# Graph layers on one core: the neighbour maxima of a tile move one whole step further behind its index list, with a third index buffer

## Chip, cores, metric

The kernel runs on one core of a Trainium2 chip. The metric is the device time of one launch in microseconds (us). The engines are named as the profile names them: PE (TensorE), DVE (VectorE), ACT (ScalarE), POOL (GpSimd) and SP (SyncE, which here only issues DMAs).

## What is computed

Two graph layers over 8 graphs of 2048 nodes with 256 features each. In layer 0 every node takes the elementwise maximum over the features of its first 25 neighbours; in layer 1 it attends to its neighbours.

```python
h = jnp.maximum(_layernorm(x, axis=-1), 0.0)
...
pri = -jnp.arange(N, dtype=jnp.float32)
scores = jnp.where(mask, pri, neg_inf)
vals, idx = jax.lax.top_k(scores, S)              # S = 25
feats = jax.vmap(lambda x, i: x[i])(X, idx)       # X is h
agg = feats.max(axis=2)
h = jnp.concatenate([X, agg], axis=-1)
out = jax.nn.relu(jnp.einsum('bnf,fo->bno', h, W) + b)
...
x = x + out
...
h = jnp.maximum(_layernorm(x, axis=-1), 0.0)
x = x + attention_layer(h, adj)                   # 4 heads of 64, softmax over the neighbours
```

## The kernel before, in words

The 16384 nodes are 128 **tiles** of 128 rows, 16 to a graph (NT = 16). The attention runs in 128 **units**, each 512 target rows of one head, also 16 to a graph. One loop over **steps** j (L464, L819, L970, L1115) holds both: with i = j + 1, step j works at several stages of layer 0, each on another tile, and on one unit. Each step has 16 **slots** s; within a slot every engine walks its own list in the order in which the code stands, and the engines meet only through semaphores.

The stages of layer 0, by the tile that step j works on:

- tile i: its two halves of adj come in, ACT makes a mask (L1014), PE turns it, ACT copies it out (L1024), PE packs the neighbours of each row into bytes (L900).
- tile i-1: DVE finds the first 25 neighbours (`first_neighbours`, slots 0 to 10). Its last instruction, L576 at slot 10, writes the index list into idx[k % 2] and raises idx_ok.
- POOL (L513 to L525) walks the tiles by itself. For each tile k it waits for idx_ok, then issues 25 indirect DMAs, the **gathers**, in three groups of 8, 8 and 9 into gath[0], gath[1], gath[2]. There is one buffer for each group, so before each group POOL waits on red_ok for the maxima of tile k-1 over that group (L520).
- tile i-2: DVE takes the maxima over the gathered rows (`take_max`, L585): group 0 at slots 4 and 5, group 1 at 9 and 10, group 2 at 14 and 15, half the features at a time. Before the first half it waits until the group's gathers have landed. `whole_max` (L591, L594) joins the three.
- tile i-3: PE turns features and maxima (L869, L871), multiplies with the layer's weights (L890), DVE adds the residual and normalises (L601 to L615), PE projects for layer 1 (L918, L920); the results are copied out at slot 0 of the next step.

The units start EDGES = NT + 4 steps in, behind the 16 tiles of the first graph, and stay that far behind. When a new graph's units begin, DVE and ACT build its attention values (`values`, L688, L692, L695; 16 pieces, one a slot); the three steps which that touches are called the **value steps** below, the others **plain steps**. In the first 14 steps DVE also normalises the rows of all 8 graphs into a table in HBM (`norm_quarter`, L625 to L638), a quarter graph every eight slots; the gathers read this table.

Of the kernel before, what the change touches and what calls it, by code (L numbers as in the profile page):

```python
# [19 lines left out]
ALU = mybir.AluOpType  # L20
# [34 lines left out]
FACTORS, VALUES, EDGES = NT + 2, NT + 3, NT + 4  # L55
# [40 lines left out]
def graph_layers(nc, x, adj, w0, b0, w1, a_src, a_dst, bias1, gamma1, beta1, c_ident, c_bits, c_base, c_bit, c_ofs, out):  # L96
    with ExitStack() as ctx:
# [76 lines left out]
        idx = [sb(f"idx{i}", [P, S], U32) for i in range(2)]  # L174
# [170 lines left out]
        def whole_run(block):  # L345

            @block.sync
            def _(sp):
# [115 lines left out]
                for j in STEPS:  # L464
                    i = j + 1
                    for s in range(NT):
# [14 lines left out]
                        if s == 0 and tile_at(i - 4) is not None:  # L481
                            store_projected(i - 4)
# [15 lines left out]
                        if s == 7 and tile_at(i - 3) is not None:  # L498
                            store_x1(i - 3)
# [4 lines left out]
                        if s == 12 and tile_at(i - 1) is not None:  # L504
                            load_hx(i - 1)
# [4 lines left out]
            @block.gpsimd  # L510
            def _(pool):
                pool.wait_ge(zero_out, 16)
                for k in range(NB):  # L513
                    b = k // NT
                    if k % NT == 0:
                        wait_table(pool, b)
                    pool.wait_ge(idx_ok, k + 1)
                    for g in range(NR):

                        free(pool, red_ok, 2 * ((k - 1) * NR + g + 1) if k else 0)  # L520
                        for i, s in enumerate(GROUPS[g]):
                            pool.indirect_dma_start(  # L522
                                out=gath[g][:, i, :], out_offset=None, in_=table[0:(b + 1) * ROWS],
                                in_offset=bass.IndirectOffsetOnAxis(ap=idx[k % 2][:, s:s + 1], axis=0),
                            ).then_inc(g_in[s], 16)  # L525

            @block.vector
            def _(dve):
# [5 lines left out]
                def first_neighbours(k, piece):  # L534
# [24 lines left out]
                    elif piece == 11:  # L559
                        top.done(v.tensor_tensor(cand[:].rearrange("p (s g) -> p s g", s=S), over(b8[:], 2, [P, S, GB]),  # L560
                                                 over(ofsc[:], 1, [P, S, GB]), ALU.subtract))
                    elif piece == 12:

                        top.done(v.scalar_tensor_tensor(cand[:], an[:].rearrange("p s g -> p (s g)"), 0.0,
                                                        cand[:], ALU.is_gt, ALU.mult))
                    elif piece < 20:
                        r, replace = divmod(piece - 13, 2)
                        eight = c32[:, 8 * r:8 * r + 8]
                        if replace:
                            top.done(v.match_replace(out=cand[:], in_to_replace=eight, in_values=cand[:], imm_value=0.0))  # L570
                        else:
                            free(dve, idx_ok, k)
                            top.done(v.max(eight, cand[:]))
                    else:

                        v.tensor_scalar(idx[k % 2][:], c32[:, 0:S], -1.0, float(k // NT * ROWS + N), ALU.mult, ALU.add)\  # L576
                         .then_inc(idx_ok, 1)
# [241 lines left out]
                for j in STEPS:  # L819
                    i = j + 1  # L820
                    for s in range(NT):
# [38 lines left out]
            def _(pe):  # L860
# [22 lines left out]
                def dense0(k):  # L883
# [3 lines left out]
                    free(pe, bytes_ok, min(k + 3, NB))  # L887
# [5 lines left out]
                def group_bytes(k):  # L893
# [3 lines left out]
                    free(pe, x1_ok, k - 2)  # L897
# [5 lines left out]
                def turn_h1(k):  # L903
                    pe.wait_ge(h1_ok, k + 1)
                    b = batch_at(k + 2, FACTORS)
# [64 lines left out]
                for j in STEPS:  # L970
                    i = j + 1
                    for s in range(NT):
                        if s == 1 and tile_at(i - 3) is not None:
                            turn_activations(i - 3)
                        if s == 5 and tile_at(i) is not None:
                            turn_mask(i, 0)
                        if s == 5 and tile_at(i - 3) is not None:
                            if i == 3:
                                pe.wait_ge(weight_in, 16 * 9)
                            dense0(i - 3)  # L980
# [7 lines left out]
                        if s == 13 and tile_at(i - 3) is not None:  # L988
                            turn_h1(i - 3)
                        if s == 15 and tile_at(i - 3) is not None:  # L990
                            project1(i - 3)
# [8 lines left out]
            def _(act):  # L1000
# [114 lines left out]
                for j in STEPS:  # L1115
                    i = j + 1
                    for s in range(NT):
# [11 lines left out]
                        if s == 0 and tile_at(i - 4) is not None:  # L1129
                            projected_out(i - 4)  # L1130
                        if s in (3, 7) and tile_at(i) is not None:
                            make_mask(i, s // 7)
                        if s == 3 and tile_at(i - 3) is not None:
                            activations_out(i - 3)
# [5 lines left out]
                        if s == 10 and tile_at(i - 3) is not None:  # L1140
                            root1(i - 3)
# [4 lines left out]
                        if s == 12 and tile_at(i - 3) is not None:  # L1146
                            normalise(i - 3)
                        if s == 14 and tile_at(i - 3) is not None:
                            h1_out(i - 3)
# [223 lines left out]
```

## Time and profile before

| | us |
|---|---|
| median of 3 runs | 4906.81 |
| lowest and highest | 4904.48, 4912.36 |
| the profiled execution, its own time | 4906.79 |
| its span, first to last instruction | 4904.0 |
| DVE busy | 4126.5 (84%) |
| POOL busy | 3150.8 (64%) |
| PE busy | 3446.7 (70%) |
| ACT busy | 2943.3 (60%) |

The share of busy time is an average over a fill, a long mixed part and a tail in which only units are left. A POOL row counts the time in which POOL makes the descriptors of a gather; the 0.3 us between two gathers stand as idle time that ended by "issue". Waits say who waited for whom; a timeline lists single instructions, with the idle time before them and what ended it in brackets. A row of windows gives the stretch, its length, the busy time of PE, PEld, DVE, ACT and POOL with the number of instructions, the granted PE clock, the DMA engines' busy share and GB/s.

### The profile page before, as it was taken

The page shows a single profiled execution, that of the slowest core. Times are in us where ns is not written, and L with a number is a line of the kernel's source. Part 1 is how long each engine was busy: PE and PEld are TensorE (multiplying, and loading weights), DVE is VectorE, ACT ScalarE, POOL GpSimd, SP SyncE. Part 2 cuts the span into 40 slices and gives each one's busy share as a digit, 9 for nine tenths or more (in the row PEclk, how much of TensorE's full clock was granted, in tenths as well). Part 3 has the DMA queues.
Part 4 walks back from the last instruction along what each step waited for, and adds up shares of the span by engine and source line. Part 5 has one row for each costly group of instructions (what it writes and reads, how often), then busy time and mean ns, then how long its engine had stood idle before and what let it go on. Part 6 is the DMA issues. An engine that isn't in the chain of part 4 may idle for free. (4 is left out here: it accounts for less than half of the span.)

```text
span 4904.0 us, 142828 instructions
## 1 busy us (share of the span) xinstructions
PE 3446.7 (70%) x56348; PEld 3059.3 (62%) x56348; DVE 4126.5 (84%) x9990; ACT 2943.3 (60%) x7050; POOL 3150.8 (64%) x3204
## 2 busy tenths in 40 slices
PE   1232338777677867777688777777687877787898
PEld 0121227766677756776577666767577766677798
DVE  4666679888988999888988899888988899887666
ACT  3333236666666666666666666666666666665776
POOL 3666776777677776777677766777677766775000
PEclk9555559998899989999799988999799998999899
DMA  6777777777677776777677776777677776776221
GB/s 190 206 214 209 192 196 184 208 200 196 173 202 200 194 198 185 199 198 204 166 197 201 198 192 180 207 204 196 175 196 201 202 197 182 203 195 145 62 80 29
DMA packets 427907, 901.35 MB, mean 184 GB/s; under 512 B 77401, under 2 KB 242914, under 8 KB 427234
## 3 DMA queue, kind: packets, MB, share of 16 engines
q0 software_dynamic: 153600, 419.64, 38.5%
q1 hardware_dynamic: 273634, 472.57, 29.8%
q8 instruction: 444, 7.27, 0.6%
q14 instruction: 229, 1.88, 0.1%
HBM read 757.15 MB, written 134.75 MB: 182 GB/s over the span
## 5 line engine op out<-in xcount | busy, mean ns | idle before, releaser
L522 POOL DMA_INDIRECT gath<-table,idx x3200 | 3150.6, 985 | 1355.6 <-issue 939.3
L1092 ACT ACTIVATE rb<-srcb,kd 128x512 bf16<-128x512 f32 x2048 | 1438.4, 717 | 1116.4 <-DVE gt L706 1107.2
L585 DVE TENSOR_REDUCE part<-gath 128x128 f32<-128x1024 f32 (+1 forms) x768 | 1527.3, 1991 | 428.9 <-DMA gath<-table,idx 421.9
L946 PE MATMUL acc<-val,gt 128*128 128x130 bf16 x24576 | 1748.1, 231 | 100.9 <-DVE gt L706 88.2
L946 PEld LDWEIGHTS acc<-val,gt 128*128 128x128 bf16 x24576 | 1591.6, 103 | 197.3 <-DVE gt L706 116.7
L706 DVE TENSOR_TENSOR gt<-rb,maskq 128x512 bf16<-128x512 bf16 x2048 | 842.7, 419 | 102.4 <-ACT rb L1092 48.5
L962 PE MATMUL macc<-val,maskq 128*128 128x65 bf16 x24576 | 854.0, 195 | 29.5 <-issue 27.9
L962 PEld LDWEIGHTS macc<-val,maskq 128*128 128x128 bf16 x24576 | 817.3, 99 | 34.1 <-issue 33.6
L880 PE MATMUL tps<-identb,mask_h 128*128 128x128 bf16 x2048 | 183.9, 242 | 428.2 <-ACT mask_h L1014 427.7
L880 PEld LDWEIGHTS tps<-identb,mask_h 128*128 128x128 bf16 x2048 | 138.4, 108 | 470.2 <-ACT mask_h L1014 455.7
L890 PE MATMUL kps<-w_sb,hT 128*128 128x256 f32 x1024 | 310.8, 456 | 2.0 <-ACT hT L1006 1.5
L1024 ACT ACTIVATE mT<-tps,minus 128x1024 bf16<-128x1024 bf16 x256 | 281.0, 1098 | 34.7 <-PE tps L880 34.5
L918 PE MATMUL cps<-r,h1T 128*128 128x264 f32 x512 | 196.4, 518 | 144.6 <-ACT h1T L1038 144.0
L1014 ACT ACTIVATE mask_h<-adj_h,minus 128x1024 bf16<-128x1024 int32 x256 | 290.4, 1134 | 0.0
L910 PE MATMUL cps<-ident,h 128*128 128x128 f32 x256 | 62.9, 332 | 315.7 <-ACT h L1034 314.9
L1078 ACT CAST val<-flat 128x520 bf16<-128x520 f32 x256 | 156.9, 618 | 204.9 <-DVE flat L692 162.6
L869 PE MATMUL cps<-ident,hx 128*128 128x128 f32 x256 | 66.1, 348 | 301.0 <-DVE agg L594 276.9
L890 PEld LDWEIGHTS kps<-w_sb,hT 128*128 128x128 f32 x1024 | 222.4, 228 | 38.5 <-ACT hT L1006 2.5
L869 PEld LDWEIGHTS cps<-ident,hx 128*128 128x128 f32 x256 | 30.0, 164 | 322.9 <-DVE agg L594 297.9
L910 PEld LDWEIGHTS cps<-ident,h 128*128 128x128 f32 x256 | 28.1, 154 | 325.5 <-ACT h L1034 325.5
L918 PEld LDWEIGHTS cps<-r,h1T 128*128 128x128 f32 x512 | 112.1, 243 | 187.9 <-ACT h1T L1038 172.5
L551 DVE MAX8 k<-key 128x8 f32<-128x256 f32 x512 | 214.6, 419 | 1.2
(132 smaller groups left out, 3864.7 us busy)
## 6 DMA issues: line engine op xcount, KB each, us to landing
adj_h<-adj SPq DMA_DIRECT2D x256, 512.0 KB
maskT_d<-mT SPq DMA_DIRECT2D x128, 512.0 KB
maskq<-maskT_d SPq DMA_DIRECT2D x128, 512.0 KB
gath<-table,idx POOLq DMA_INDIRECT x3200
srcb<-src_d SPq DMA_DIRECT2D x128, 256.0 KB
hp_d<-hps SPq DMA_DIRECT2D x128, 130.0 KB
hpl<-hp_d SPq DMA_DIRECT2D x128, 130.0 KB
hq<-hp_d SPq DMA_DIRECT2D x32, 520.0 KB
```

The source lines that it names most:

```text
L522: pool.indirect_dma_start(out=gath[g][:, i, :], out_offset=None, in_=table[0:(b + 1) * ROWS], in_offset=bass.IndirectOffsetOnAxis(ap=idx[k ...
L551: top.done(v.max(eight, key[:]))
L585: v.tensor_reduce(part[:, g, c], gath[g][:, :, c].rearrange("p s c -> p c s"), AX_X, ALU.max)\
L706: v.tensor_tensor(gt[n % D][:].rearrange("p (t r) -> p t r", t=Q), rb[n % DR][:].rearrange("p (t r) -> p t r", t=Q), maskq[q % 2][:, :, jt ...
L880: ins = turn(tps[:, i * P:(i + 1) * P], mask_h[hf][:, i * P:(i + 1) * P], identb[:])
L890: mm(o, hT[:, i, :], w0_sb[:, i, :], start=(i == 0), stop=False)
L918: mm(cps[:, 0:W1N], h1T[:, i, :], r1[:, i, :], start=(i == 0), stop=(i == 1))
L946: ins = mm(o, gt[n % D][:, t * P:(t + 1) * P], val[:, jt * H + h, part, :], start=(jt == 0 and part == 0 and t % 2 == 0), stop=(jt == NT - ...
L962: ins = mm(macc[:, t * w:(t + 1) * w], maskq[q % 2][:, t, jt, :], val[:, jt * H + h, part, E + 1:V], start=(t == 0 and jt == 0 and part == ...
L1014: a.activation(mask_h[hf][:], adj_h[hf][:], ACT.Square, bias=minus1[:, 0:1], scale=4.0, accum_out=chk[k // NT % 2][:, 0, m % (2 * NT):m % ...
L1024: a.activation(mT[k % 2][:, hf * (NT // 2):(hf + 1) * (NT // 2), :].rearrange("p t r -> p (t r)"), tps[:], ACT.Sign, bias=minus1[:, 0:1], ...
L1092: a.activation(rb[n % DR][:], srcb[h % 2][:], ACT.Relu, bias=kd[b % 2][:, jt, h:h + 1], scale=BIG).then_inc(relu_ok, 1)
```

## The change

The steps at which the maxima and everything behind them are done move by one: maxima from tile i-2 to i-3, turning, dense product, residual, norm and projection from tile i-3 to i-4 (DENSE = 4), the copy to HBM from i-4 to i-5, the load of hx from tile i-1 to i-2. Their slots stay. FACTORS, VALUES and EDGES grow by one, so the units and the attention values begin one step later and keep their distance to the maxima, and the loop has one step more. The index list has a third buffer. The gather buffers stay three, one for each group, and POOL's own program and waits are as before but for the index buffer that it reads. Of every instruction and DMA there are as many as before.

```diff
+DENSE = 4
-FACTORS, VALUES, EDGES = NT + 2, NT + 3, NT + 4
+FACTORS, VALUES, EDGES = NT + DENSE - 1, NT + DENSE, NT + DENSE + 1
...
-        idx = [sb(f"idx{i}", [P, S], U32) for i in range(2)]
+        idx = [sb(f"idx{i}", [P, S], U32) for i in range(3)]
...
-                        if s == 0 and tile_at(i - 4) is not None:
-                            store_projected(i - 4)
+                        if s == 0 and tile_at(i - DENSE - 1) is not None:
+                            store_projected(i - DENSE - 1)
...
-                        if s == 12 and tile_at(i - 1) is not None:
-                            load_hx(i - 1)
+                        if s == 12 and tile_at(i - 2) is not None:
+                            load_hx(i - 2)
...
-                                in_offset=bass.IndirectOffsetOnAxis(ap=idx[k % 2][:, s:s + 1], axis=0),
+                                in_offset=bass.IndirectOffsetOnAxis(ap=idx[k % 3][:, s:s + 1], axis=0),
...
-                            if tile_at(i - 3) is not None:
-                                residual_norm(i - 3, piece)
+                            if tile_at(i - DENSE) is not None:
+                                residual_norm(i - DENSE, piece)
...
-                        if tile_at(i - 2) is not None and s in MAXES:
-                            take_max(i - 2, *MAXES[s])
-                        if tile_at(i - 2) is not None and s in (11, 15):
-                            whole_max(i - 2, s // 15)
+                        if tile_at(i - 3) is not None and s in MAXES:
+                            take_max(i - 3, *MAXES[s])
+                        if tile_at(i - 3) is not None and s in (11, 15):
+                            whole_max(i - 3, s // 15)
...
-                        if s == 1 and tile_at(i - 3) is not None:
-                            turn_activations(i - 3)
+                        if s == 1 and tile_at(i - DENSE) is not None:
+                            turn_activations(i - DENSE)
...
-                            dense0(i - 3)
+                            dense0(i - DENSE)
```

How the order of the instructions changes is seen at two places. The first is DVE at the index list of the second tile (idx1), step j = 1. Before (x0, mv0, rs0, nm0 belong to the table, c32 and idx to the index list, gath and part to the maxima):

```order
L573 MAX c32<-cand 128x8
L585 TENSOR_REDUCE part<-gath1 128x128
L625 BN_STATS st0<-x0_1 128x6 x4
L576 TENSOR_SCALAR idx1<-c32 128x25
L585 TENSOR_REDUCE part<-gath1 128x128
L630 BN_AGGR mv0<-st0 128x2 x4
L591 TENSOR_TENSOR part<-part 128x256
```

Now:

```order
L574 MAX c32<-cand 128x8
L626 BN_STATS st0<-x0_1 128x6 x4
L577 TENSOR_SCALAR idx1<-c32 128x25
L631 BN_AGGR mv0<-st0 128x2 x4
L634 COPY rs0_1<-mv0 128x4
```

The maxima of the first tile no longer stand in the step that makes the index list of the second, but in the step behind it, beside that of the third. The second place is POOL at the second and third tile. Before:

```order
L522 DMA gath0<-table,idx1 128x256 [waits red_ok,idx_ok]
L522 DMA gath0<-table,idx1 128x256 x7
L522 DMA gath1<-table,idx1 128x256 [waits red_ok]
L522 DMA gath1<-table,idx1 128x256 x7
L522 DMA gath2<-table,idx1 128x256 [waits red_ok]
L522 DMA gath2<-table,idx1 128x256 x8
L522 DMA gath0<-table,idx0 128x256 [waits red_ok,idx_ok]
```

Now:

```order
L523 DMA gath0<-table,idx1 128x256 [waits red_ok,idx_ok]
L523 DMA gath0<-table,idx1 128x256 x7
L523 DMA gath1<-table,idx1 128x256 [waits red_ok]
L523 DMA gath1<-table,idx1 128x256 x7
L523 DMA gath2<-table,idx1 128x256 [waits red_ok]
L523 DMA gath2<-table,idx1 128x256 x8
L523 DMA gath0<-table,idx2 128x256 [waits red_ok,idx_ok]
```

POOL's order and its waits are the same; only the index buffer of the third tile is another, and the maxima that raise red_ok now stand one step further down DVE's list.

## Rows read from the trace of the kernel before

**Rows 1.** The page: busy us of each engine, share, instructions.
```profile
PE 3446.7 (70%) x56348; PEld 3059.3 (62%) x56348; DVE 4126.5 (84%) x9990; ACT 2943.3 (60%) x7050; POOL 3150.8 (64%) x3204
```

**Rows 2.** Waits, whole span: who for whom, us total, times, longest.
```profile
POOL gath L522 <- issue: 939.3, 3063, 5.8
...
DVE part L585 <- DMA gath<-table,idx: 421.9, 94, 12.3
...
POOL gath L522 <- DVE idx L576: 404.7, 99, 64.4
...
POOL gath L522 <- DVE part L585: 11.6, 38, 0.3
```

**Rows 3.** Groups by form: busy us, mean ns, idle before, releasers.
```profile
L585 DVE TENSOR_REDUCE part<-gath 128x128 f32<-128x1152 f32 x256 | 541.6, 2121 | 421.5 <-DMA gath<-table,idx 419.9 <-issue 1.6
```

**Rows 4.** Timeline of POOL, one plain step: start, us, instruction, idle before.
```profile
2438.27 0.94 POOL L522 DMA_INDIRECT gath<-table,idx  x1 [17.29 <-DVE idx L576]
...
2469.03 0.94 POOL L522 DMA_INDIRECT gath<-table,idx  x1 [0.30 <-issue]
...
2470.79 0.95 POOL L522 DMA_INDIRECT gath<-table,idx  x1 [0.81 <-DVE idx L576]
```

**Rows 5.** Timeline of DVE over the same plain step.
```profile
2444.03 2.19 DVE L585 TENSOR_REDUCE part<-gath 128x128 f32<-128x1152 f32 x1
...
2460.14 1.94 DVE L585 TENSOR_REDUCE part<-gath 128x128 f32<-128x1024 f32 x1
...
2479.19 2.14 DVE L585 TENSOR_REDUCE part<-gath 128x128 f32<-128x1152 f32 x1 [5.02 <-DMA gath<-table,idx]
```

**Rows 6.** Windows, one plain, three value steps: length, PE PEld DVE ACT POOL busy.
```profile
2504.80:2534.10 29.30, 24.14 (x445) 21.77 (x441) 29.06 (x72) 21.33 (x54) 22.17 (x23) 1.00 0.63 180
...
2306.70:2347.90 41.20, 25.54 (x367) 23.14 (x364) 32.02 (x89) 24.02 (x54) 25.44 (x27) 0.83 0.85 182
...
2347.90:2385.10 37.20, 24.84 (x359) 22.24 (x354) 36.96 (x84) 24.22 (x58) 28.03 (x25) 0.80 0.62 172
...
2385.10:2437.80 52.70, 28.77 (x323) 24.29 (x324) 50.84 (x106) 35.84 (x86) 28.09 (x25) 0.69 0.61 153
```

**Rows 7.** Windows: one whole graph of 16 steps.
```profile
2306.70:2865.60 558.90, 428.56 (x7051) 382.01 (x7048) 500.56 (x1195) 362.88 (x886) 395.47 (x400) 0.89 0.73 194
```

**Rows 8.** Timeline of POOL: the last gather.
```profile
4505.54 1.17 POOL L522 DMA_INDIRECT gath<-table,idx  x1 [0.30 <-issue]
```

**Rows 9.** Waits of POOL in 64.5:530, then 750:1192, then 1192:4507.
```profile
POOL gath L522 <- DVE idx L576: 120.9, 13, 64.4
...
POOL gath L522 <- DVE idx L576: 31.7, 10, 16.6
...
POOL gath L522 <- DVE idx L576: 251.5, 74, 17.7
```

**Rows 10.** Windows: the step right behind the values.
```profile
2437.83:2470.35 32.52, 32.44 (x733) 30.74 (x731) 29.44 (x71) 21.89 (x57) 24.38 (x25) 1.00 0.72 218
```

**Rows 11.** Windows: the two steps around the first graph's values.
```profile
681.20:715.10 33.90, 10.61 (x40) 6.98 (x40) 28.57 (x54) 10.76 (x21) 26.27 (x26) 0.55 0.79 200
715.10:764.60 49.50, 23.28 (x261) 19.19 (x262) 45.98 (x89) 29.84 (x56) 25.69 (x26) 0.59 0.65 160
```

**Rows 12.** Timeline of DVE while the tables are made.
```profile
383.12 1.41 DVE L625 BATCH_NORM_STATS2 st<-x 128x6 f32<-128x256 f32 x4 [4.66 <-DMA x<-x]
...
393.37 4.09 DVE L585 TENSOR_REDUCE part<-gath 128x128 f32<-128x1152 f32 x2 [5.45 <-DMA gath<-table,idx]
...
399.87 1.41 DVE L625 BATCH_NORM_STATS2 st<-x 128x6 f32<-128x256 f32 x4 [0.17 <-DMA x<-x]
...
406.73 1.86 DVE L585 TENSOR_REDUCE part<-gath 128x128 f32<-128x1024 f32 x1
...
421.72 0.16 DVE L576 TENSOR_SCALAR idx<-c 128x25 uint32<-128x25 f32 x1
```

**Rows 13.** Waits of DVE in 64.5:530.
```profile
DVE part L585 <- DMA gath<-table,idx: 43.1, 8, 9.6
```

More of the change, by code:

```diff
@@ L497, in _ @@
                             store_out(v // H)
-                        if s == 7 and tile_at(i - 3) is not None:
-                            store_x1(i - 3)
+                        if s == 7 and tile_at(i - DENSE) is not None:
+                            store_x1(i - DENSE)
                         if s == 9 and u is not None and u % H == 0:
@@ L886, in dense0 @@
                     free(pe, x1_ok, k)
-                    free(pe, bytes_ok, min(k + 3, NB))
+                    free(pe, bytes_ok, min(k + DENSE, NB))
                     o = kps[:, NG:2 * NG]
@@ L896, in group_bytes @@
                     pe.wait_ge(mT_ok, 2 * k + 2)
-                    free(pe, x1_ok, k - 2)
+                    free(pe, x1_ok, k - DENSE + 1)
                     free(pe, bytes_ok, k)
@@ L987, in _ @@
                             group_bytes(i)
[L988 to L991, printed above, removed]
+                        if s == 13 and tile_at(i - DENSE) is not None:
+                            turn_h1(i - DENSE)
+                        if s == 15 and tile_at(i - DENSE) is not None:
+                            project1(i - DENSE)
                         u, t = masked_at(j, s)
@@ L1128, in _ @@
                         u0, u1, u2 = (unit_at(j - EDGES - d) for d in range(3))
-                        if s == 0 and tile_at(i - 4) is not None:
-                            projected_out(i - 4)
+                        if s == 0 and tile_at(i - DENSE - 1) is not None:
+                            projected_out(i - DENSE - 1)
                         if s in (3, 7) and tile_at(i) is not None:
                             make_mask(i, s // 7)
-                        if s == 3 and tile_at(i - 3) is not None:
-                            activations_out(i - 3)
+                        if s == 3 and tile_at(i - DENSE) is not None:
+                            activations_out(i - DENSE)
                         if s in (6, 10) and tile_at(i) is not None:
@@ L1139, in _ @@
                             factors(b, s - 9)
-                        if s == 10 and tile_at(i - 3) is not None:
-                            root1(i - 3)
+                        if s == 10 and tile_at(i - DENSE) is not None:
+                            root1(i - DENSE)
                         if s == 10 and u1 is not None and u1 < UNITS - NQ * H:
@@ L1145, in _ @@
                             row_squares(u1)
[L1146 to L1149, printed above, removed]
+                        if s == 12 and tile_at(i - DENSE) is not None:
+                            normalise(i - DENSE)
+                        if s == 14 and tile_at(i - DENSE) is not None:
+                            h1_out(i - DENSE)
                         u = masked_out_at(j, s)
```

8 lines of the change are left out of this document (4 added, 4 removed).

## The prediction

> **What bounds the kernel now.** The page first [rows 1]: DVE is busy 84% of the span, and POOL, at 64%, looks like an engine with time to spare. The waits over the whole span correct that [rows 2]: POOL's 64% leaves out the 0.3 us of "issue" before almost every gather, 939.3 us together, so POOL is at work for 3150.8 + 939.3 = 4090 us of the 4441 us in which it has tiles. What it truly idles is the wait for an index list: 404.7 us in 99 waits, of which 64.4 us is the start. And DVE idles 421.9 us for gathers that have not landed, nearly all of it (419.9 us) at the third group [rows 3]. Each of the two waits for the other; the buffers, the other thing POOL waits for, cost nothing (11.6 us in 38 waits, longest 0.3 us, the ordinary issue gap).
>
> The timelines of one plain step show how both can wait. POOL gets the index list at 2438.27 us, issues its gathers, 0.94 us and a gap of 0.30 each where nothing disturbs them, and ends the 25th at 2469.03 + 0.94 = 2469.97; a tile costs POOL 2469.97 + 0.30 - 2438.27 = 32.0 us [rows 4]. It then waits 0.81 us for the next list. DVE wrote that list at slot 10, went on to slot 14, and was held there for 5.02 us, until 2479.19, when the third group had landed, 9.2 us behind its issue [rows 5]. What DVE loses there delays everything behind it, the next list too, and then POOL stands idle. DVE by itself needs less than POOL for a plain step: 29.06 us busy in a step of 29.30 without a wait [rows 6]. In the three value steps it is the reverse: DVE is busy 32.02 + 36.96 + 50.84 = 119.8 us, POOL needs for three tiles 81.56 us in 77 gathers and 0.3 us before each, so for 75 of them 102.3 us. Over a whole graph [rows 7] DVE is busy 500.6 us, POOL at work 395.5 + 400 x 0.3 = 515 us, and the graph takes 558.9 us. So the loop runs at neither engine's pace: over 40 us a graph are lost because POOL may not run ahead of DVE's list and DVE must wait for what POOL has only just issued.
>
> **The change, part by part.** All counts of instructions and DMAs stay, and SP's loads and stores of the moved stages keep their slots, so the sums are about idle time alone. I count POOL's idle time, because the end of the program hangs on POOL's last gather: it ends at 4505.54 + 1.17 = 4506.7 us [rows 8], and the rest, about 397 us to the end of the span, is the landing, the last maxima and the units behind them. EDGES grows with the maxima, so the same units follow the last maxima as before: that rest stays, and the one step more is paid only in the fill.
>
> POOL's idle time behind the start, less the 0.3 us that each gap would have cost anyway [rows 9]: fill and tables 120.9 - 64.4 - 12 x 0.3 = 52.9 us; first units with the first values 31.7 - 10 x 0.3 = 28.7; the long mixed part, with six times values, 251.5 - 74 x 0.3 = 229.3.
>
> *Plain steps.* With the maxima a step later, the list of tile k is written at slot 10 of one step, while POOL may begin tile k only at slot 5 of the next, when the maxima of tile k-1 free the first buffer. So POOL never waits for a list again; it waits for buffers or not at all. In plain steps it does not: DVE's list is made in 29.1 us, POOL needs 32.0, so DVE is the one that arrives early at slot 14, waits there for POOL, and by then has freed the first buffer long ago. In the plain step above the first buffer is free at 2460.14 + 1.94 = 2462.1, and DVE stands at slot 14 at 2479.19 - 5.02 = 2474.2 [rows 5], 12.1 us later; POOL, which has finished the tile a landing of 9.2 us before DVE passes slot 14, finds it free. Idle in plain steps: 0.
>
> *Value steps.* Here DVE needs 119.8 us and POOL 102.3: POOL runs ahead until it stands at a buffer. How far it can be ahead: the third buffer is free at 2444.03 + 2.19 = 2446.2; nine gathers (11.3 us) and the landing (9.2) make 2467.0 with the 0.3 between; DVE is at slot 14 at 2474.2, of which the step behind the values loses about 3 us to a PE that is busy 32.44 of 32.52 us [rows 10]. So some 4 to 5 us ahead; I take 5. Idle per value phase: 119.8 - 102.3 - 5 = 12.5 us, six times 75 us. Bounds: no lead at all, 17.5 us; twice the lead, 7.5. The long part then falls from 229.3 to 75: **-154 us** (-124 to -184). Once more for the first graph's values: DVE 28.57 + 45.98 = 74.6 us in those two steps, POOL for 50 of their 52 gathers (51.96 us and 0.3 each) 65.2 us [rows 11]; idle 9.4 - 5, say 5 instead of 28.7: **-24 us** (-19 to -29).
>
> *Fill.* While the tables are made, gathers set nothing. The wait for a quarter of x ends every half step, and from one at slot 2 to the next (DVE's part, ACT, a store, a load) it is 383.12 to 399.87 to 420.3 us (the list at 421.72 stands 1.4 us behind it), some 36 us a step against POOL's 32; the 5.45 us wait for gathers lies in the shadow of the next one for x, which still takes 0.17 us [rows 12]. So the 36 us steps stay, and POOL's idle time with them. But at the end of this stretch POOL is a tile behind: one tile more at 31.3 us (25 x 1.25), less the 13.1 us by which it now starts earlier in a step (slot 5 ends at 406.73 + 1.86 = 408.6, the list came at 421.72), less the 9.6 us that DVE lost on the first tile's gathers [rows 13]: **+9 us** (0 to +31).
>
> *Contention.* Gathers beside DVE's work are longer. In the value steps 25 gathers are busy 28.0 to 28.1 us [rows 6] against 24.4 in the step behind [rows 10]. In all, the 3200 gathers take 3150.8 us [rows 1] where 0.946 us each, the usual one, would make 3027: 124 us. DVE's busy share rises from 500.6/558.9 = 0.90 to about 0.94, and POOL will work through more of the values: by proportion 5 to 10% of 124, **+10 us** (0 to +20). The Trainium skill, "SBUF — State Buffer", § Who interferes with whom, infers that a tensor_tensor takes only the shared read interface and so does not hold up the making of descriptors. The values are tensor_tensors of f32, and the rows show 3.7 us more; by that sentence this term would be 0 and the sum 4738 us, but the measurement decides.
>
> Sum, against the profiled execution (4906.79 us, the median but for 0.02): 4906.8 - 154 - 24 + 9 + 10 = **4748 us**. With all bounds one way: 4906.8 - 184 - 29 = 4694, and 4906.8 - 124 - 19 + 31 + 20 = 4815.
>
> **The rivals.** *A. The buffer takes the list's place in plain steps too.* Of the 229 us, the value phases hold about 6 x 27, some 160; the other 70 are small waits in plain steps. If POOL, whose steps are uneven, meets an occupied buffer as often as it met a missing list, they stay: 4748 + 70 = 4818 us. Against it speaks the 12.1 us between slot 5 and slot 14.
>
> *B. The landing grows, and it is slower than before.* The third group is now issued across slots 15 to 9, where the loads of adj and of masks (slots 4, 8, 10) are issued. A landing over 12.1 us turns the plain step round: DVE, held at slot 14, frees the first buffer later than POOL needs it, and POOL loses the excess in each of about 88 plain steps. From 1.8 us on (a landing of 13.9) this eats the 159 us gained; at 15 us it costs 2.9 x 88 = 255, and the time is 5003 us. For it: the DMA engines are already 0.63 to 0.85 busy in these windows [rows 6]. Against it: the landing of 9.2 us belongs to gathers of a step with 0.72 [rows 10], in the midst of these.
>
> *C. Contention that grows.* Were each plain tile as slow as one in the value steps, 3.7 x 88 = 326 us come on top: 5074 us. It decides at 1.8 us a tile. The same section of the Trainium skill says that the engine that comes second is blocked fully; this rival is that rule taken at its word. The trace speaks against it: the step of [rows 10] has DVE busy for 29.44 of 32.52 us and its 25 gathers still take 24.4 us.
>
> *D. Nothing comes of it.* Another chain holds a plain step at 33 us or more, and DVE's wait only moves to it: 4907 us. PE is the candidate, busy through the whole step behind the values [rows 10]. Against it: the step of 29.30 us has PE busy 24.14 [rows 6].
>
> **How the numbers follow.** The sum above has 0.76; A 0.10, B 0.05, C 0.05, D 0.04. The likeliest is 4748 us. Main case and A lie between 4694 and 4818; with a little more on both sides the range is 4690 to 4830, and leaves out B, C and D, 0.14, and the edges. A measurement of this kernel can tell about 0.2%, 9.8 us. Faster by more: the sum, A, and the mild part of C, 0.87. Within: D, 0.04. Slower: B and the rest of C, 0.09.
>
> **What the next profile would show.** Right: POOL's waits for L577, behind the start, are gone; waits for part (L586) appear, some 12 us in every value phase and next to none in plain steps; a graph of 16 steps takes about 530 us (515 + 12.5 and the contention), plain steps about 32 us each, DVE's wait at the third group falls to some 3 us a plain step; the stretch behind the last gather is still about 397 us. Wrong: waits for part of 1 us and more in plain steps (A or B, told apart by the landing of the third group); gathers clearly over 0.985 us on average (C); plain steps of 33 us with PE or ACT waited for (D); a table stretch with steps longer than 36 us, which would mean that the fill costs more than a tile.

## The result, and the profile after

The changed kernel takes 4782.66 us (median of 4 runs, 4782.05 to 4785.23) where the kernel before takes 4906.03 us on the same chip: a ratio of 0.9747, 95% interval 0.9730 to 0.9764. The forecast was 4748 us, in a range of 4690 to 4830. The profiled execution took 4785.23 us, its span 4781.4, which is 122.6 us less than the span before.

The busy line of the page, and under it the waits of POOL and DVE for one another over the whole span, answer to [rows 1] and [rows 2]:

```profile
PE 3403.7 (71%) x56348; PEld 3028.8 (63%) x56348; DVE 4126.4 (86%) x9990; ACT 2944.0 (62%) x7050; POOL 3180.3 (67%) x3204
```

```profile
POOL gath L523 <- issue: 949.7, 3116, 0.3
...
DVE part L586 <- DMA gath<-table,idx: 253.9, 72, 12.7
...
POOL gath L523 <- DVE part L586: 186.1, 75, 22.5
...
POOL gath L523 <- DVE idx L577: 67.6, 9, 65.1
```

POOL's wait for lists has gone from 404.7 us to 67.6, of which 65.1 is the start. The wait for buffers, 11.6 us before, is 186.1 now, and DVE's wait for gathers has fallen from 421.9 to 253.9 us. The gathers themselves are 29.5 us longer: 3200 of them at 994 ns where they took 985. The groups by form show that line with all that POOL idles, the kernel before first and the changed one second:

```profile
L522 POOL DMA_INDIRECT gath<-table,idx x3200 | 3150.6, 985 | 1355.6 <-issue 939.3 <-DVE idx L576 404.7 <-DVE part L585 11.6
```

```profile
L523 POOL DMA_INDIRECT gath<-table,idx x3200 | 3180.1, 994 | 1203.4 <-issue 949.7 <-DVE part L586 186.1 <-DVE idx L577 67.6
```

Idle time 1203.4 - 1355.6 = -152.2, busy time +29.5: together -122.7 us, which is the whole change of the span. The last gather shows the same. It stands in POOL's timeline (start, us, instruction, idle before in brackets) and answers to [rows 8]:

```profile
4382.99 0.95 POOL L523 DMA_INDIRECT gath<-table,idx  x1 [0.31 <-issue]
```

It ends at 4383.94; behind it are 397.5 us to the end of the span, before 397.3.

A plain step now, first in POOL's timeline (the last gather of one tile, the first of the next; against [rows 4]), then in DVE's (the first and third group's maxima; against [rows 5]):

```profile
2477.94 0.95 POOL L523 DMA_INDIRECT gath<-table,idx  x1 [0.30 <-issue]
...
2508.93 0.95 POOL L523 DMA_INDIRECT gath<-table,idx  x1 [0.30 <-issue]
2510.18 0.94 POOL L523 DMA_INDIRECT gath<-table,idx  x1 [0.30 <-DVE idx L577]
```

```profile
2499.33 1.94 DVE L586 TENSOR_REDUCE part<-gath 128x128 f32<-128x1024 f32 x1
...
2518.13 2.14 DVE L586 TENSOR_REDUCE part<-gath 128x128 f32<-128x1152 f32 x1 [4.77 <-DMA gath<-table,idx]
```

The tile costs POOL 2510.18 - 2477.94 = 32.2 us, without a gap longer than the usual 0.30. DVE is the one that arrives early, and it passes 8.25 us behind the end of the last gather (2509.88). Over all plain steps in which DVE waits there, the mean is 7.8 us (8.2 before).

Windows of the changed kernel (columns as in [rows 6]): the three value steps, the step behind them, a plain step, and a whole graph, which answers to [rows 7]:

```profile
2263.10:2299.30 36.20, 28.30 (x386) 24.40 (x383) 31.99 (x89) 23.93 (x52) 27.40 (x29) 0.81 0.74 196
2299.30:2336.90 37.60, 24.32 (x336) 21.63 (x332) 37.10 (x85) 24.30 (x59) 29.88 (x26) 0.80 0.73 194
2336.90:2388.80 51.90, 30.45 (x370) 25.70 (x371) 50.63 (x106) 35.91 (x87) 28.00 (x27) 0.68 0.56 151
2388.80:2421.50 32.70, 29.68 (x638) 27.61 (x635) 29.50 (x71) 21.71 (x55) 23.61 (x25) 1.00 0.84 201
...
2480.10:2509.50 29.40, 24.09 (x445) 21.81 (x442) 29.16 (x71) 21.34 (x54) 22.39 (x24) 1.00 0.82 228
2231.20:2767.00 535.80, 415.26 (x7046) 369.96 (x7043) 500.32 (x1196) 363.15 (x885) 396.91 (x400) 0.92 0.75 202
```

A graph takes 535.8 us for 558.9. In the second and third value steps and the step behind them DVE still sets the pace, and POOL stands at a buffer. POOL's timeline of that phase, its waits for maxima:

```profile
2355.72 1.01 POOL L523 DMA_INDIRECT gath<-table,idx  x1 [4.13 <-DVE part L586]
...
2379.49 1.89 POOL L523 DMA_INDIRECT gath<-table,idx  x1 [12.21 <-DVE part L586]
...
2414.02 0.95 POOL L523 DMA_INDIRECT gath<-table,idx  x1 [1.66 <-DVE part L586]
```

POOL's waits for maxima in 64.5:530, then 750:1192, then 1192:4384, against [rows 9]:

```profile
POOL gath L523 <- DVE part L586: 63.1, 17, 22.5
...
POOL gath L523 <- DVE part L586: 9.8, 6, 7.1
...
POOL gath L523 <- DVE part L586: 112.3, 49, 12.9
```

Read by tiles, from the start of the first gather of the first tile named to that of the tile behind the last (idle: POOL's waits for a list or a buffer in between, less 0.3 us each):

| tiles | before: us a tile, idle | changed: us a tile, idle |
|---|---|---|
| 2 to 13, table in the making | 35.7, 53.0 | 34.6, 35.8 |
| 66 to 71, round a graph's values | 38.1, 30.1 | 35.9, 17.3 |
| 72 to 81, plain | 33.3, 11.9 | 32.2, 0 |

The first row leaves out what stands ahead of the second tile. It begins at 119.23 us where it began at 96.2, because POOL waits for the first tile's maxima, now a step later (POOL's timeline):

```profile
119.23 0.95 POOL L523 DMA_INDIRECT gath<-table,idx  x1 [22.47 <-DVE part L586]
```

At the start of the fourteenth tile 8.9 us of this are left (534.0 us for 525.1).

### The profile page after: what moved, and what is told of

It is laid out like the page before. It is cut to its first block and busy times, and to the rows that moved or that the text cites. A ratio compares the mean times of both kernels' runs of the same rounds, so it can differ in the third digit from the quotient of the medians.

```text
span 4781.4 us, 142829 instructions
## 1 busy us (share of the span) xinstructions
PE 3403.7 (71%) x56348; PEld 3028.8 (63%) x56348; DVE 4126.4 (86%) x9990; ACT 2944.0 (62%) x7050; POOL 3180.3 (67%) x3204
## 3 DMA queue, kind: packets, MB, share of 16 engines
q1 hardware_dynamic: 273634, 472.57, 30.1%
## 5 line engine op out<-in xcount | busy, mean ns | idle before, releaser
L523 POOL DMA_INDIRECT gath<-table,idx x3200 | 3180.1, 994 | 1203.4 <-issue 949.7
L947 PE MATMUL acc<-val,gt 128*128 128x130 bf16 x24576 | 1726.7, 230 | 98.4 <-DVE gt L707 85.9
L586 DVE TENSOR_REDUCE part<-gath 128x128 f32<-128x1024 f32 (+1 forms) x768 | 1527.7, 1991 | 262.9 <-DMA gath<-table,idx 253.9
L947 PEld LDWEIGHTS acc<-val,gt 128*128 128x128 bf16 x24576 | 1571.7, 103 | 190.2 <-DVE gt L707 112.3
L1025 ACT ACTIVATE mT<-tps,minus 128x1024 bf16<-128x1024 bf16 x256 | 281.2, 1099 | 34.4 <-PE tps L881 34.2
L574 DVE MAX8 c<-cand 128x8 f32<-128x200 f32 x512 | 184.4, 360 | 1.1
```

Source lines behind the costliest of these rows:

```text
L523: pool.indirect_dma_start(out=gath[g][:, i, :], out_offset=None, in_=table[0:(b + 1) * ROWS], in_offset=bass.IndirectOffsetOnAxis(ap=idx[k ...
L586: v.tensor_reduce(part[:, g, c], gath[g][:, :, c].rearrange("p s c -> p c s"), AX_X, ALU.max)\
L947: ins = mm(o, gt[n % D][:, t * P:(t + 1) * P], val[:, jt * H + h, part, :], start=(jt == 0 and part == 0 and t % 2 == 0), stop=(jt == NT - ...
L1025: a.activation(mT[k % 2][:, hf * (NT // 2):(hf + 1) * (NT // 2), :].rearrange("p t r -> p (t r)"), tps[:], ACT.Sign, bias=minus1[:, 0:1], ...
```

## The experiments

Each run is compared with the kernel before on its own chip; where runs on different chips are set side by side, it is by these ratios. The changed kernel was run twice more, with what was expected of it:

> The changed kernel once more, as the measure for the runs beside it on this chip: 0.975 of the kernel before, within 0.003.

> The changed kernel once more, as the measure for the two runs beside it: 4780 to 4800 us, waits for part 185 to 200 us.

It took 4793.99 us, 0.9735 (0.9719 to 0.9751), beside runs 3, 5 and 6, and 4781.95 us, 0.9758 (0.9742 to 0.9775), beside runs 7 and 8. Runs 1, 2, 4, 9 and 10 had none beside them.

**1. The third index buffer alone.** The kernel before with three lists, nothing moved:

```diff
-        idx = [sb(f"idx{i}", [P, S], U32) for i in range(2)]
+        idx = [sb(f"idx{i}", [P, S], U32) for i in range(3)]
...
```

> The kernel before with a third index buffer and nothing moved. My theory (what pays is the time between a tile's list and its maxima, the buffer is only what makes it safe): no change, 4906 us within 10, POOL's waits for the list stay at about 405 us and DVE's for the gathers at about 420. Rival (POOL or DVE was held by the index buffers): POOL's waits for the list fall, 4890 us or less.

4927.93 us for 4926.74, a ratio of 0.9997 (0.9987 to 1.0008). The waits for lists, over the whole span, stay:

```profile
POOL gath L522 <- DVE idx L576: 419.3, 97, 65.4
```

The buffer alone brings nothing; the gain comes with the distance. (The whole step with two lists was not run.)

**2. Does POOL set the pace of plain steps now?** The changed kernel with 24 gathers a tile; the 25th neighbour is left out of the maximum:

```diff
-GROUPS = (range(0, 8), range(8, 16), range(16, S))
+GROUPS = (range(0, 8), range(8, 16), range(16, S - 1))
```

> The changed kernel with 24 gathers a tile: the 25th neighbour is left out of the maxima. My theory (POOL sets the pace of the changed kernel's plain steps): 1.25 us less in each of about 88 plain tiles and in the 6 between tables and units, next to nothing in the tables and the value steps: 4782.7 - 118 = 4665 us, within 20. Rival (PE, ACT or another chain holds the plain steps at 32 us by now): 4770 to 4783 us.

4655.28 us, a ratio of 0.9445 (0.9417 to 0.9474): 0.029 to 0.031 under the changed kernel, 143 to 154 us. A plain tile takes 31.0 us where it took 32.1, about one gather less, and POOL has no idle time there: it sets the pace. DVE's maxima shrink with it, but only by 0.4 us a tile (4070.5 us busy for 4126.8). Round a graph's values, where POOL does not set the pace, six tiles still take 35.3 to 36.0 us each (35.9 to 36.8 in the changed kernel), and POOL waits the longer (222.2 us for maxima in all). More came than was expected in part because the stretch in which the table is made, where nothing was expected, gained too: 33.2 us a tile for 34.4 to 35.1 in the three profiles of the changed kernel.

**3. Half a step instead of a whole one.** The changed kernel with the first two groups' maxima half a step earlier, and two lists:

```diff
...
+                        if g == 0:
+                            free(dve, agg_ok, k)
...
-                MAXES = {4: (0, 0), 5: (0, 1), 9: (1, 0), 10: (1, 1), 14: (2, 0), 15: (2, 1)}
+                MAXES = {4: (3, 2, 0), 5: (3, 2, 1), 9: (2, 0, 0), 10: (2, 0, 1), 14: (2, 1, 0), 15: (2, 1, 1)}
...
-                        if tile_at(i - 3) is not None and s in (11, 15):
+                        if tile_at(i - 3) is not None and s in (3, 8):
...
```

The added wait keeps a tile's first maxima from overwriting part before the join of the tile ahead has read it.

> The maxima only about half a step later than before: group 0 at slots 9 and 10, group 1 at 14 and 15 of the step in which group 0 used to be taken, group 2 at slots 4 and 5 of the next; two index buffers, all behind the maxima as in the changed kernel. My theory (it matters only that a tile's 25 gathers and their landing have more than 20 slots): plain steps at POOL's 32 us as in the changed kernel, and POOL begins a tile 11 slots earlier, so that the fill costs some 20 us less: 20 us below the changed kernel on the same chip, 0 to 33 below. Rival (a whole step is needed, since POOL begins at the list again and waits for it): POOL's waits for the list come back, 50 us or more above the changed kernel.

4856.92 us, 0.9862 (0.9846 to 0.9879): 63 us above the changed kernel beside it. Both expectations missed. POOL's waits in it:

```profile
POOL gath L523 <- DVE part L588: 238.1, 106, 12.5
...
POOL gath L523 <- DVE idx L577: 67.4, 8, 65.3
```

No list is waited for behind the start, so half a step is enough for the lists. The waits for maxima are 40 us more than beside it (197.7). By tiles POOL's idle time in the six value phases grows by 32 us, of which 14 are one gap that the profile puts down to "issue"; POOL now waits mostly at the third buffer there. While the table is made the steps are longer (37.7 us a tile for 35.1), and DVE waits longer for x. DVE's waits in 150:510, the changed kernel first, then this one:

```profile
DVE st L626 <- DMA x<-x: 97.0, 20, 9.8
```

```profile
DVE st L628 <- DMA x<-x: 119.0, 20, 10.6
```

Why x comes later is not shown: from issue to landing its loads take 7.9 us here (median) and the table's stores 5.8, in the three profiles of the changed kernel 6.7 to 7.6 and 3.8 to 5.8. Behind the last gather the program took 408.7 us for 397.2, which stays unexplained.

**4. Less work for DVE in the value phase.** The third term of each value is not computed but left at zero:

```diff
-                        v.tensor_tensor(o[:, :, 2, :], vt, o[:, :, 1, :], ALU.subtract).then_inc(val_ok, 1)
+                        dve.sem_inc(val_ok, 1)
...
+                    v.memset(val[:, :, 2, :], 0.0)
```

> The changed kernel without the DVE instruction that makes the third bf16 term of the attention values (that term is left at zero). My theory (in the value steps DVE is the slower one and POOL stands at an occupied buffer): DVE loses 16 x 0.61 = 9.8 us of work in each of 7 value phases, POOL's waits for part fall by about as much, 4782.7 - 68 = 4715 us, within 20; the gathers of the value steps lengthen less. Rival (POOL, with its longer gathers, is what holds the value steps): only the shorter gathers pay, 4760 to 4783 us.

4732.34 us, 0.9602 (0.9572 to 0.9631): 0.013 to 0.016 under the changed kernel, 66 to 77 us for 71 us of DVE's busy time (4055.7 for 4126.8 us). In the value phases DVE's work goes into the time almost one to one. POOL's waits for maxima:

```profile
POOL gath L523 <- DVE part L586: 163.7, 71, 21.1
```

That is 34 us less than the 197.7 us of the first of the two runs of the changed kernel. POOL's gathers are 16 us shorter (3161.1 for 3177.2), and 7 us are gained behind the last one. These profiles stand on two chips, and the few us that are left cannot be assigned.

**5. The same DVE work, less for PE.** Two terms instead of three; DVE's third operation stays and overwrites the second term, PE multiplies a third less:

```diff
-K3 = 3
+K3 = 2
...
-                        v.tensor_tensor(o[:, :, 2, :], vt, o[:, :, 1, :], ALU.subtract).then_inc(val_ok, 1)
+                        v.tensor_tensor(o[:, :, 1, :], vt, o[:, :, 1, :], ALU.subtract).then_inc(val_ok, 1)
```

> The changed kernel with attention values of two bf16 terms instead of three: PE does two thirds of the units' matmuls, DVE keeps all its instructions (the third term overwrites the second). It is the measure for the next run. My theory: plain steps are POOL's and stay, only the tail of units (17 us each at a busy PE) gets shorter, 13 units by 3 to 5 us: 40 to 65 us below the changed kernel. Rival (PE holds a part of the plain steps): 100 us or more below it.

4721.75 us, 0.9584 (0.9565 to 0.9603): 72 us below the changed kernel, a little over the theory's 40 to 65. The sum hides where. Behind the last gather, in the units alone, 43 us are gained (353.9 us for 397.2), as the theory had it. The last gather ends at 4364.70 us, 28.7 us earlier than beside it (4393.35), where nothing was expected: POOL's waits for maxima are 16.5 us less and its gathers 12.2 us shorter. A lighter PE brings little to a value phase: POOL's idle time there, by tiles, falls from 17.0 to 15.7 us. PE is not what holds POOL there.

**6. The same with more buffers.** Run 5 with a second buffer for the first two groups, and none for the third:

```diff
...
-        gath = [sb(f"gath{g}", [P, len(GROUPS[g]), C]) for g in range(NR)]
+        gath = [[sb(f"gath{g}_{i}", [P, len(GROUPS[g]), C]) for i in range(1 + (g < 2))] for g in range(NR)]
...
-                        free(pool, red_ok, 2 * ((k - 1) * NR + g + 1) if k else 0)
+                        n = len(gath[g])
+                        free(pool, red_ok, 2 * ((k - n) * NR + g + 1) if k >= n else 0)
...
```

> The kernel of two terms with a second buffer for the first and the second group of gathers, in the memory that the third term leaves. My theory (what POOL still idles in the value steps and in the fill is the wait for a gather buffer): POOL's waits for part fall from about 186 to under 40 us, the gathers lengthen by some 10 to 20 us, and the time is 90 to 130 us below the kernel of two terms. Rival (POOL is held there by something else, or DVE holds the value steps whatever POOL does, as much as plain steps can't make up): under 30 us below it.

4678.54 us, 0.9497 (0.9478 to 0.9516): 43 us below run 5, between the two expectations. POOL's waits for maxima fall from 181.2 to 131.3 us, and every one of over 0.4 us now stands at the third buffer, as in this value phase (POOL's timeline):

```profile
2316.96 1.01 POOL L524 DMA_INDIRECT gath<-table,idx  x1 [6.62 <-DVE part L587]
...
2360.10 1.01 POOL L524 DMA_INDIRECT gath<-table,idx  x1 [10.12 <-DVE part L587]
```

Some 17 us are gained by the start of the fourteenth tile, most of the rest in the value phases, where 11.9 us of idle time a phase remain for 15.7. The smallest number of buffers of any group holds POOL, and I had counted two buffers as if all three groups had them.

**7. The first maxima earlier in the step.** The changed kernel, only the slots of the first two groups:

```diff
-                MAXES = {4: (0, 0), 5: (0, 1), 9: (1, 0), 10: (1, 1), 14: (2, 0), 15: (2, 1)}
+                MAXES = {1: (0, 0), 2: (0, 1), 7: (1, 0), 8: (1, 1), 14: (2, 0), 15: (2, 1)}
```

> The changed kernel with the maxima of the first group three slots earlier (slots 1 and 2 for 4 and 5) and those of the second two slots earlier (7 and 8 for 9 and 10); the third group stays at 14 and 15. Theory (in the value phases POOL stands at the first buffer, 11 to 13 us of the 16 a phase, and the lead that POOL has is the stretch of DVE's list between one tile's first maxima and its wait at slot 14): three slots of the heavy steps are some 6 to 9 us, of which the third buffer, one step round at slots 14 and 15, lets POOL use about half, as the run with two more buffers showed its own wait there of 8.6 to 16 us. Some 4 us in each of the six phases, and once 5 us behind the table stretch: 20 to 40 us below the changed kernel, waits for part from about 198 to about 160 us, those of the first buffer in a value phase under 7 us. Rival (the wait only goes on to the second and the third buffer): within 10 us of the changed kernel, waits for part in sum as there.

4719.33 us, 0.9633 (0.9620 to 0.9646): it computes all of the reference and is 62.6 us below the changed kernel beside it, more than the 20 to 40 expected. The theory's reason is wrong all the same. In a value phase the wait only goes on to the third and second buffer (POOL's timeline):

```profile
2307.65 1.01 POOL L523 DMA_INDIRECT gath<-table,idx  x1 [6.63 <-DVE part L586]
...
2321.41 1.28 POOL L523 DMA_INDIRECT gath<-table,idx  x1 [2.27 <-DVE part L586]
...
2341.27 0.94 POOL L523 DMA_INDIRECT gath<-table,idx  x1 [8.74 <-DVE part L586]
```

17.6 us less three gaps, and 17.3 us a phase on the mean of six, where the changed kernel beside it has 17.4: here the rival was right. What fell is the stretch in which the table is made, from 34.4 to 32.0 us a tile, and the gathers' own time, from 3174.9 to 3150.7 us. DVE's timeline shows why the stretch fell. A quarter of the table on DVE, from its first piece L626 to its last L639, in the changed kernel:

```profile
385.30 1.41 DVE L626 BATCH_NORM_STATS2 st<-x 128x6 f32<-128x256 f32 x4 [2.52 <-DMA x<-x]
...
389.54 1.88 DVE L586 TENSOR_REDUCE part<-gath 128x128 f32<-128x1024 f32 x1 [0.19 <-issue]
...
392.20 1.86 DVE L586 TENSOR_REDUCE part<-gath 128x128 f32<-128x1024 f32 x1
393.99 0.15 DVE L639 SCALAR_TENSOR_TENSOR nm<-mv,rs 128x4 f32<-128x4 f32 x1
```

and with the earlier slots:

```profile
390.46 1.40 DVE L626 BATCH_NORM_STATS2 st<-x 128x6 f32<-128x256 f32 x4 [0.80 <-DMA x<-x]
...
392.63 1.86 DVE L586 TENSOR_REDUCE part<-gath 128x128 f32<-128x1024 f32 x1
...
397.17 0.16 DVE L639 SCALAR_TENSOR_TENSOR nm<-mv,rs 128x4 f32<-128x4 f32 x1
```

8.8 us for a quarter become 6.9, because one of two maxima that stood between its pieces is gone, and the other quarter of a step loses one likewise. POOL has 4.6 us of idle time left in these twelve tiles, so the stretch now runs at POOL's pace.

**8. All maxima earlier.** Slots 1, 2, 6, 7, 11, 12, the joins at 8 and 13:

```diff
-                MAXES = {4: (0, 0), 5: (0, 1), 9: (1, 0), 10: (1, 1), 14: (2, 0), 15: (2, 1)}
+                MAXES = {1: (0, 0), 2: (0, 1), 6: (1, 0), 7: (1, 1), 11: (2, 0), 12: (2, 1)}
...
-                        if tile_at(i - 3) is not None and s in (11, 15):
+                        if tile_at(i - 3) is not None and s in (8, 13):
...
```

> The changed kernel with all maxima three slots earlier: slots 1, 2, 6, 7, 11, 12 for 4, 5, 9, 10, 14, 15, and the joins at 8 and 13 for 11 and 15. Theory (the spacing counts, not the slot): from the first maxima to the wait at the third group are ten slots as before, DVE waits at slot 11 for what it waited for at slot 14 and so all of its list comes later by what it gained; the lead in the value phases stays. Only behind the table stretch, where DVE waits for no gather, POOL has gained three slots, some 5 us once: within 10 us of the changed kernel, waits for part 180 to 200 us. Rival (the place in the step counts, because the heavy pieces stand in its second half): 20 us or more below the changed kernel, with the first buffer's wait in a value phase under 8 us.

4768.45 us, 0.9737 (0.9724 to 0.9750), 13.5 us below the changed kernel: a little over what the theory allowed, and below its rival's 20. The value phases keep 17 us of idle time each. The table stretch gains 17 us and the plain steps give some of it back: gathers take 3189.1 us, 14 more than beside it.

**9 and 10. Which half of run 7 does what.** The earlier slots only up to the sixteenth step, and only behind it:

```diff
+                EARLY = {1: (0, 0), 2: (0, 1), 7: (1, 0), 8: (1, 1), 14: (2, 0), 15: (2, 1)}
...
+                        maxes = EARLY if i < NT else MAXES
...
+                        maxes = MAXES if i < NT else EARLY
...
```

> The changed kernel with the earlier slots (1, 2, 7, 8 for the first two groups) only in the steps up to the sixteenth, in which the table is made; behind them the slots of the changed kernel. In the run with the earlier slots throughout the tiles 1 to 13 took 32.0 us each for 34.4 beside it. Theory (the maxima at slots 4, 5, 9 and 10 stand between the five pieces of a quarter of the table, and lengthen the chain from one load of x to the next): this part of the gain, 12 tiles by 2.4 us and about 4 us of an earlier second tile, comes whole: 30 to 36 us below the changed kernel, POOL's waits for part between 64.5 and 530 us about 23 us instead of 54. Rival (it is POOL that gained, not the chain of x, and the lag comes back at the first values): within 15 us of the changed kernel.

> The other half: the slots of the changed kernel while the table is made, the earlier ones from the seventeenth step on. Theory: the waits for part in a value phase only go on to the second and third buffer, 16 to 18 us a phase as before, and what is gained is gathers that are less disturbed, 24 us of POOL's busy time in the run with both, so 20 to 30 us below the changed kernel, and with the other half the 63 us of the run with both. Rival (gains do not add, because the second half lives on POOL's lag from the first): under 12 us below the changed kernel, or over 40.

Run 9: 4751.63 us, 0.9692 (0.9679 to 0.9706). Run 10: 4760.55 us, 0.9708 (0.9695 to 0.9721). Against the three ratios of the changed kernel (0.9735, 0.9747, 0.9758) that is 21 to 32 and 13 to 25 us. Both theories held in kind, with a little less than they named. By the mean of the three, 0.9747, it is 27 and 19 us, together 46 of the 56 us of run 7 by the same measure. Run 9's waits for maxima in 64.5:530, where the changed kernel has 63.1 us:

```profile
POOL gath L523 <- DVE part L586: 25.6, 12, 16.8
```

and in run 10, over the whole span, POOL's gathers and all waits:

```profile
L523 POOL DMA_INDIRECT gath<-table,idx x3200 | 3147.2, 983 | 1214.3 <-issue 953.1 <-DVE part L586 196.1 <-DVE idx L577 65.1
```

The waits stay at 196 us, the gathers fall back to the 3150 us of the kernel before.

## Why the prediction was right, and where it was off

**The mechanism was right.** POOL waits for no list behind its start, plain steps run at POOL's pace with no idle time (32.2 us for the 32.0 forecast), the rest behind the last gather stays (397.5 us). Runs 1 and 2 show it from both sides: the list's buffer alone brings nothing, and what is taken from POOL comes out of the time. Rivals A and B are out by the changed profile: no waits in plain steps, and a landing that is no longer than before. D is out by the plain steps, which take 32.2 us and not 33.

**The sizes were off by 35 us**, all but the fill toward a smaller gain. The terms, by the same account as in the prediction (idle time less 0.3 us a wait):

| term | forecast | measured |
|---|---|---|
| long mixed part | -154 | 112.3 + 1.5 - 54 x 0.3 = 97.6, less 229.3: -131.7 |
| first graph's values | -24 | 9.8 + 0.3 - 7 x 0.3 = 8.0, less 28.7: -20.7 |
| fill, table | +9 | 63.1 - 17 x 0.3 = 58.0, less 52.9: +5.1 |
| contention | +10 | 3180.1 - 3150.6: +29.5 |

They make -117.8; the remaining 5 us of the 122.7 are other gaps before gathers (the longest 5.8 us before, 0.3 now) less 0.7 at the start.

*The value phase* is the largest miss: 16.3 us idle in each, where 12.5 was forecast in bounds of 7.5 to 17.5. The step that failed is the 119.8 of "119.8 - 102.3 - 5". It adds up busy time, and it takes in a step that is not DVE's. In the first of the three value steps DVE is busy for 32.0 of 36.2 us and waits for POOL:

```profile
DVE part L586 <- DMA gath<-table,idx: 3.4, 1, 3.4
```

DVE sets the pace in the other two and in the step behind them. Those take 122.2 us with 117.2 busy, and DVE's waits in them, in turn, account for 4.3 of the 5:

```profile
DVE flat L689 <- DMA hpl<-hp_d: 0.3, 1, 0.3
...
DVE rs L613 <- ACT rs L1031: 1.0, 1, 1.0
...
DVE gt L707 <- PE acc L947: 1.9, 1, 1.9
DVE graw L726 <- PE acc L947: 1.1, 1, 1.1
```

In these windows POOL makes 78 gathers in 81.5 us, with 0.3 before each; for the 75 of three tiles that is 100.9 us. (The 102.3 of the prediction is 101.9 by its own rows, and its 65.2 is 65.0.) The difference is 122.2 - 100.9 = 21.3 us. POOL idles 18.0 us less three gaps, 17.1, in this phase, which leaves 4.2 us for the lead. So the lead of 5 was nearly right, and the two sides of the difference were mis-sized. What more lead would bring, runs 6 and 7 show: a freer first buffer is worth only what the next buffers allow, and POOL then stands at the second and third. Run 4 shows the size of the whole thing to be DVE's work, run 5 that PE has little part in it.

*Contention* was the worst in proportion, three times the forecast and beyond its bound of 20. Rival C in its mild form came true: 994 ns a gather instead of 985. The step that failed is "by proportion": I let the excess grow with DVE's busy share. Run 10 refutes that: DVE's busy time (4127.7 us) and the number of gathers are the changed kernel's, and the excess of nearly 30 us is gone.

What counts is which work stands beside which gathers. POOL's and DVE's timelines of the changed kernel, laid side by side, show it. 446 gathers with nothing but maxima (L586) beside them take 947 ns on the mean, as do the 158 beside which DVE does nothing. 154 with more than 0.4 us of the values' tensor_tensors (L689, L693, L696) beside them take 1356 ns. One of these, POOL's line and DVE's:

```profile
2330.19 2.79 POOL L523 DMA_INDIRECT gath<-table,idx  x1 [0.30 <-issue]
...
2329.93 0.68 DVE L696 TENSOR_TENSOR val<-flat,val 128x520 bf16<-128x520 f32 x1
2330.53 0.69 DVE L693 TENSOR_TENSOR flat<-flat,val 128x520 f32<-128x520 f32 x1
2331.14 0.69 DVE L689 TENSOR_TENSOR flat<-hpl,eBB 128x520 f32<-128x520 f32 x1
```

In run 10 there are 155 such gathers, at 1187 ns: that is 26 of the 33 us by which its gathers are shorter. The Trainium skill, "SBUF — State Buffer", § Who interferes with whom, infers that a tensor_tensor does not hold up the making of descriptors. The trace speaks against it. So does run 4, which leaves out L696: its 111 such gathers take 1233 ns. Run 5, which keeps all of them, has gathers 12 us shorter too, but there it is the others that shrink (149 such at 1319 ns). This is a sorting of gathers by what stands beside them, and no run puts one instruction beside them by itself. That the second engine is blocked fully, which rival C takes at its word, the same section of the Trainium skill says of DVE's two-port modes; no row here shows in which mode DVE ran.

*The fill* came out near its forecast, and that is luck in part, since a premise of it was wrong. The prediction held the table's steps at 36 us: "gathers set nothing" there. The trace of the kernel before says otherwise. In six of the twelve steps from 93.7 to 524.7 us DVE waits 5.5 to 9.6 us for gathers, and these take 37.3 to 41.9 us; the six without such a wait take 31.8 to 33.1. Only in the one of [rows 12] was there a wait for x left behind it (0.17 us). In the other five x had landed when DVE came to it, as here (DVE's timeline, kernel before):

```profile
251.02 4.08 DVE L585 TENSOR_REDUCE part<-gath 128x128 f32<-128x1152 f32 x2 [6.90 <-DMA gath<-table,idx]
...
257.25 1.39 DVE L625 BATCH_NORM_STATS2 st<-x 128x6 f32<-128x256 f32 x4
```

In the changed kernel DVE waits for no gather in that stretch (43.1 us before), and a tile takes 34.6 us. That made good 14 of the 23 us by which the second tile begins later. And runs 7 and 9 show that the maxima, standing between the pieces of a quarter, set part of the rest: that stretch had another 29 us to give (12 tiles by 2.4), which the prediction took for fixed.

## What to carry to other kernels

When two engines wait for each other in turn through single buffers, count neither one's busy share but what each needs in a step alone; a step more of distance brings both to the slower one's pace, and more distance or buffers at one stage only move the wait to the stage with the fewest. In a phase where the other engine is the slower one, take its whole step, waits included, and not its busy time, and only the steps in which it does not itself wait for the first. Where a chain of short dependent pieces runs through an engine's list, look at what long work stands between the pieces: moving four maxima by two or three slots was worth half as much as the change itself.

## What the runs showed of the hardware

A gather's time on POOL is not its own: the same 3200 gathers took from 3147 to 3189 us in kernels that differ only in the slots of DVE's maxima (runs 10 and 8), with four in five single ones at 0.94 to 0.96 us and the excess in the rest. In the two heavy value steps of the changed kernel 53 gathers took 1104 ns each (groups of POOL in 2299.3:2388.8):

```profile
L523 POOL DMA_INDIRECT gath<-table,idx x53 | 58.5, 1104 | 31.9 <-DVE part L586 16.6 <-issue 15.2
```

These two steps hold all 48 of the graph's tensor_tensors for the values, and the gathers beside those are the long ones, while tensor_reduces of f32 (the maxima) leave a gather at its 947 ns. The values account for 63 of the 153 us by which the changed kernel's gathers exceed 0.946 us each; what makes the others long stays open, and no run isolated one instruction.
